# Key stack rows renumbered: dimension times eight plus copy, one transfer per copy

### What is the reference?

```python
def proj(x, W, b):
    y = x @ W.T + b
    return y.reshape(B, -1, HEADS, D_K).transpose(0, 2, 1, 3)
qh, kh, vh = (proj(q, Wq, bq), proj(k, Wk, bk), proj(v, Wv, bv))
scores = jnp.abs(jnp.einsum('bhsd,bhtd->bhst', qh, kh) / math.sqrt(D_K))
attn = jax.nn.softmax(scores, axis=-1)
out = jnp.einsum('bhst,bhtd->bhsd', attn, vh)
```

### What was edited?

The rows of the stack are renumbered to dimension times eight plus copy. One transfer now carries both halves of the heads of one copy: it reads 2888 contiguous bytes on each of 128 partitions and writes partitions s, s+8, s+16 and so on, so that a layer has 8 transfers. They are issued in the order of `STACK_ORDER`. The query parts change their order to head, dimension, copy, and each reader is adapted. The wait for the key parts moves into the helper (for layer 3 it now stands behind the wait for the last scores of layer 2).

```diff
--- before.py
+++ after.py
@@ -47,6 +47,7 @@
 Q_PART = (0, 0, 0, 1, 1, 1, 2, 2)
 K_PART = (0, 1, 2, 0, 1, 2, 0, 1)
 STACK = len(Q_PART)
+STACK_ORDER = (0, 4, 1, 5, 2, 6, 3, 7)
 SLOTS3_WIDTH = NB * E * GROUPS * GROUP
 
 OVER = 6
@@ -284,8 +285,12 @@
 
     M.kT0 = parts_over("keys_high", 8 * NB * CE)[:, :].rearrange("p (m t) -> p m t", m=8)
     keys = sb("keys", [128, 8 * NB * CE])
-    M.kstack = keys[0:16 * STACK, 0:8 * NB * C].bitcast(BF16).rearrange("p (h t) -> p h t", h=HEADS)
+    def stack_in(home):
+
+        return home[0:16 * STACK, 0:8 * NB * C].bitcast(BF16).rearrange("p (h x) -> p h x", h=8)
+
     M.slot.append(keys[:, 0:SLOT_WIDTH])
+    M.kstack = [None] + [stack_in(keys)] * 3
 
     moved = parts_over("slots_and_moved", SLOTS3_WIDTH + NB * E * S + 4 * NB * D)
     M.slots = moved[0:S, 0:SLOTS3_WIDTH].rearrange("p (b e g c) -> p b e g c", b=NB, e=E, g=GROUPS)
@@ -326,7 +331,7 @@
 
     M.ctx_high = parts_over("ctx_high", KD * NB * CE)[:, :].rearrange("p (k b t) -> p k b t", k=KD, b=NB)
     parts = sb("query_parts_or_active", [128, KD * NB * CE])
-    M.qparts = parts[0:S, 0:HEADS * STACK * 16 // 2].bitcast(BF16).rearrange("p (h n d) -> p h n d", h=HEADS, n=STACK)
+    M.qparts = parts[0:S, 0:HEADS * STACK * 16 // 2].bitcast(BF16).rearrange("p (h d n) -> p h d n", h=HEADS, n=STACK)
     M.places = parts[0:S, 0:NB * PAIR_SLOTS].rearrange("p (b n) -> p b n", b=NB)
     M.answers = parts[:, 0:GROUPS * D].rearrange("p (q d) -> p q d", q=GROUPS)
     M.ident16 = sb("ident16", [128, 128], BF16)
@@ -538,12 +543,12 @@
         n = slot_number(e)
         sp.dma_start(M.slot[n][:, 0:2 * KD * H_OF[3]], A["experts3"][e]).then_inc(M.slot_loaded[n], 16)
 
-    def stack_keys():
-
-        for s in range(STACK):
-            for m in range(KD):
-                sp.dma_start(M.kstack[16 * s:16 * s + 16, 8 * m:8 * m + 8, :], M.kparts[:, K_PART[s], m, :])\
-                    .then_inc(M.k_stacked, 16)
+    def stack_keys(L):
+
+        sp.wait_ge(M.k_parts.sem, M.k_parts.at(str(L)))
+        for s in STACK_ORDER:
+            sp.dma_start(M.kstack[L][s:16 * STACK:STACK, :, :], M.kparts[:, K_PART[s], :, :].rearrange("p m t -> p (m t)"))\
+                .then_inc(M.k_stacked, 16)
 
     def load_small(names):
         for name, shape, dt, same in small_loads():
@@ -580,8 +585,7 @@
     sp.wait_ge(M.filled.sem, M.filled.at("out0.1"))
     for half in range(2):
         load_half(0, 2, half)
-    sp.wait_ge(M.k_parts.sem, M.k_parts.at("1"))
-    stack_keys()
+    stack_keys(1)
 
     def wait_pass(L, p):
         wait_copied(sp, M, L, p)
@@ -603,8 +607,7 @@
     load("cos", M.cos, A["cos"])
     load("sin", M.sin, A["sin"])
 
-    sp.wait_ge(M.k_parts.sem, M.k_parts.at("2"))
-    stack_keys()
+    stack_keys(2)
     for p in range(2):
         wait_pass(1, p)
         for half in range(2):
@@ -612,9 +615,8 @@
     wait_quad(sp, M, 1, PASSES[1] - 1, QUADS - 1)
     load("matrices_3", M.wset[1][:, :], A["matrices3"])
 
-    sp.wait_ge(M.k_parts.sem, M.k_parts.at("3"))
     sp.wait_ge(M.filled.sem, M.filled.at(f"s2.{HEADS_ALL - 1}"))
-    stack_keys()
+    stack_keys(3)
     for p in range(2):
         wait_pass(2, p)
         for half in range(2):
@@ -738,7 +740,7 @@
         out = bank(M, name)[0:16 * STACK, 0:8 * S // 2].bitcast(BF16)
         for j in range(8):
             h = half * 8 + j
-            op = pe.transpose(out[:, j * S:(j + 1) * S], M.qparts[:, h, :, :].rearrange("p n d -> p (n d)"), M.ident16[0:S, 0:S])
+            op = pe.transpose(out[:, j * S:(j + 1) * S], M.qparts[:, h, :, :].rearrange("p d n -> p (d n)"), M.ident16[0:S, 0:S])
         op.then_inc(M.filled.sem, M.filled.one(name))
 
     def first_values(which):
@@ -759,7 +761,8 @@
             k = [buf[:, h // 2, b * CE:(b + 1) * CE] for buf in (M.kT0, M.kT0_low)]
             split_products(name, bank(M, name)[0:S, 0:CE], [(*q, *k)])
         else:
-            l, r = M.qstack[:, h, b * S:(b + 1) * S], M.kstack[:, h, b * C:(b + 1) * C]
+            start = (h // 8 * NB + b) * C
+            l, r = M.qstack[:, h, b * S:(b + 1) * S], M.kstack[L][:, h % 8, start:start + C]
             fill(name, [(bank(M, name)[0:S, 0:C], l, r, True, True)])
 
     def turn_probs(L, hh):
@@ -823,7 +826,7 @@
             keep_busy(BUSY_PHASE)
             for name, _ in stack_units(L, 0):
                 empty(name)
-            pe.wait_ge(M.k_stacked, 16 * STACK * KD * L)
+            pe.wait_ge(M.k_stacked, 16 * STACK * L)
         for hh in range(AHEAD):
             scores(L, hh)
         if L == 0:
@@ -1383,8 +1386,8 @@
         act.wait_ge(before.sem, before.at((L, b)))
         heads = slice(b * HEADS, (b + 1) * HEADS)
         s = [n for n in range(STACK) if Q_PART[n] == which]
-        act.activation(M.qparts[:, :, s[0]:s[-1] + 1, :],
-                       M.q.rearrange("p (h d) -> p h d", d=16)[:, heads, :].unsqueeze(2).broadcast_to([S, HEADS, len(s), 16]),
+        act.activation(M.qparts[:, :, :, s[0]:s[-1] + 1],
+                       M.q.rearrange("p (h d) -> p h d", d=16)[:, heads, :].unsqueeze(3).broadcast_to([S, HEADS, 16, len(s)]),
                        ACT.Copy).then_inc(after.sem, after.one((L, b)))
 
     def mixture_with_slots():
@@ -1677,7 +1680,7 @@
 
         own = query_heads(M.q, b)
         dve.wait_ge(M.q_split["high"].sem, M.q_split["high"].at((L, b)))
-        dve.tensor_tensor(own, own, M.qparts[:, :, Q_PART.index(0), :], ALU.subtract)\
+        dve.tensor_tensor(own, own, M.qparts[:, :, :, Q_PART.index(0)], ALU.subtract)\
             .then_inc(M.q_split["rest"].sem, M.q_split["rest"].one((L, b)))
 
     def query_low(L, b):
@@ -1686,10 +1689,10 @@
         low, groups = Q_PART.index(2), Q_PART.count(2)
 
         def copies(ap):
-            return ap.unsqueeze(2).broadcast_to([S, HEADS, groups, 16])
-
-        dve.tensor_tensor(M.qparts[:, :, low:low + groups, :], copies(query_heads(M.q, b)),
-                          copies(M.qparts[:, :, Q_PART.index(1), :]), ALU.subtract).then_inc(M.q_split["low"].sem, M.q_split["low"].one((L, b)))
+            return ap.unsqueeze(3).broadcast_to([S, HEADS, 16, groups])
+
+        dve.tensor_tensor(M.qparts[:, :, :, low:low + groups], copies(query_heads(M.q, b)),
+                          copies(M.qparts[:, :, :, Q_PART.index(1)]), ALU.subtract).then_inc(M.q_split["low"].sem, M.q_split["low"].one((L, b)))
 
     def all_queries(L):
```

### Where does the old version spend its time?

How to read it: one execution, slowest core, us unless ns; L and a number is a source line. 1 busy time by engine, 2 the same in 40 slices (tenths; PEclk the granted TensorE clock), 3 DMA queues, 4 the chain that set the end, 5 groups by cost and what they waited for, 6 DMA issues and landing times.

```text
span 560.2 us, 11829 instructions; the slowest of 8 cores (544.4 to 560.2 us)
## 1 busy us (share of the span) xinstructions
PE 484.4 (86%) x4544; PEld 328.9 (59%) x4544; DVE 318.3 (57%) x862; ACT 249.5 (45%) x645; POOL 85.3 (15%) x70
## 2 busy tenths in 40 slices
PE   2999999889989998996778797898959799997695
PEld 2988878553324776775623366677525348775552
DVE  3768757178434458771575347665636456764522
ACT  3531545216534247672123324765525443865221
POOL 0401870032000056120230000023100000000000
PEclk9999999868878888586777898999979999999699
DMA  7720032997999910000059984003994978005070
GB/s 189 219 90 4 6 99 56 310 310 83 112 319 326 315 36 2 1 2 1 0 65 114 306 276 149 3 2 44 112 241 173 350 265 310 1 2 197 30 288 29
DMA packets 17483, 76.13 MB, mean 136 GB/s; under 512 B 3904, under 2 KB 11409, under 8 KB 13076
## 3 DMA queue, kind: packets, MB, share of 16 engines
q1 hardware_dynamic: 17428, 75.38, 49.5%
HBM read 66.30 MB, written 0.20 MB: 119 GB/s over the span
## 4 chain that ended last, share of the span: by engine, by line
PE 71%; DVE 9%; issue 7%; DMA 6%; ACT 5%; DVEq 2%; ACTq 0%; SPq 0%
PE ring L664 31%; PE ring L679 13%; PE wide L791 7%; PE wide L962 6%; DMA expert_weights<-in_experts 5%; PE wide L817 3%; PE ring L986 3%; PE wide L810 2%; PE ring L962 2%; DVEq L1932 2%; DVE queries_or_hidden L1537 1%; DMA expert_weights<-in_wk 1%; PE ring L911 1%; DVE negmax L1529 1%; PE ring L741 1%
## 5 line engine op out<-in xcount | busy, mean ns | idle before, releaser
L679 PE MATMUL ring<-ident,weights 100*121 100x100 f32 x384 | 68.8, 291 | 8.0 <-ACT weights L1207 7.9
L1154 ACT ACTIVATE queries_or_hidden<-ring 128x256 f32<-128x256 f32 (+4 forms) x83 | 36.3, 441 | 82.4 <-PE ring L664 63.5
L679 PEld LDWEIGHTS ring<-ident,weights 100*121 100x121 f32 x384 | 57.3, 197 | 16.4 <-ACT weights L1207 12.1
L1537 DVE COPY queries_or_hidden<-ring 121x300 f32<-121x300 f32 x96 | 44.5, 463 | 32.5 <-PE ring L679 27.1
L1529 DVE TENSOR_REDUCE negmax<-ring 100x1 f32<-100x361 f32 x96 | 49.0, 524 | 11.5 <-PE ring L664 11.2
L1207 ACT ACTIVATE weights<-scores_kept,negmax 100x361 f32<-100x361 f32 x64 | 38.0, 594 | 36.5 <-DVE negmax L1526 32.8
L817 PE MATMUL wide<-ident 128*128 128x112 bf16 x424 | 43.2, 231 | 0.0
L1207 ACT ACTIVATE weights<-ring,negmax 100x361 f32<-100x361 f32 x64 | 35.9, 564 | 15.1 <-DVE negmax L1529 15.1
L664 PE MATMUL ring<-wide_values,queries_or_hidden 128*32 128x256 f32 x480 | 38.3, 439 | 3.0 <-issue 3.0
L1912 DVE COPY wide_values<-expert_weights 128x512 f32 x78 | 36.0, 514 | 8.0 <-issue 4.5
L791 PE MATMUL wide<-queries_or_hidden,values 121*32 121x100 f32 x576 | 37.4, 270 | 2.8 <-ACT queries_or_hidden L1154 1.4
(11 more groups left out here) (312 smaller groups left out, 939.5 us busy)
## 6 DMA issues: line engine op xcount, KB each, us to landing
expert_weights<-in_experts SPq DMA_DIRECT2D x18, 2048.0 KB, 13.5
expert_weights<-in_experts SPq DMA_DIRECT2D x8, 1536.0 KB, 18.8
keys<-key_parts SPq DMA_DIRECT2D x48, 180.5 KB, 12.1
matrices<-in_matrices SPq DMA_DIRECT2D x2, 1280.0 KB, 10.9
keys<-in_experts SPq DMA_DIRECT2D x1, 2048.0 KB, 8.3
expert_weights<-in_matrices SPq DMA_DIRECT2D x1, 1280.0 KB, 20.8
expert_weights<-in_wk SPq DMA_DIRECT2D x2, 512.0 KB, 7.5
expert_weights<-in_wv SPq DMA_DIRECT2D x2, 512.0 KB, 9.3
```

Source lines behind the costliest of these rows:

```text
L679: op = pe.transpose(o, i, ident[0:rows, 0:rows])
L1154: act.activation(dst, src, fn, **kw).then_inc(done.sem, done.one(name))
L1537: dve.tensor_copy(M.probsT[:, hh % 4, :], bank(M, name)[0:KP, 0:KT * S]).then_inc(done.sem, done.one(name))
```

### What were the times without the change?

| what | value |
|---|---|
| median of 3 runs | 556.57 us (556.44 to 571.46) |
| the profiled execution's own time | 561.95 us |
| its span, slowest core | 560.2 us |
| PE, DVE, ACT, POOL busy | 484.4, 318.3, 249.5, 85.3 us |
| share of the last chain: PE, DVE, issue, DMA, ACT | 71%, 9%, 7%, 6%, 5% |
| key stack transfers | 48 of 180.5 KB, median 12.1 us from issue to landing |
| DMA packets | 17483; under 512 B 3904, under 2 KB 11409, under 8 KB 13076 |
| SyncE issuing a stack (three stacks) | 11.36, 10.36, 10.96 us, from 129.42, 285.83 and 386.59 us |
| granted TensorE clock, 157 to 161 us and 302 to 306 us | 0.55, 0.50 |

### What was expected?

TensorE was taken to carry most of the chain, with pauses beside the key stacks. Pauses (7 to 9 us) and slow clock (2 to 3) would save 10 us: 556.6 - 10 = 546.5 us, range 537 to 556.

### What happened to the run time?

New time over old: 0.9646, so faster.

| | before | after |
|---|---|---|
| median | 557.12 us (556.44 to 571.46) | 537.57 us (536.33 to 538.77) |
| profiled execution, its own time and its span | 561.95, 560.2 us | 537.72, 535.9 us |
| mean span of the eight cores | 551.4 us | 531.6 us |

The kernel is faster: ratio 0.9646, 95% interval 0.9618 to 0.9674. Now and then an execution takes some per cent longer at a lower granted clock, as the one of 571.46 us; the ratios leave such slow runs out.

A forecast was written before the change was run, and what follows sets the result against it.

The forecast's parts named there:

- The price is in the pauses, not in the stack's landing: Beside the key stacks: no engine waits for stacked keys; TensorE pauses 13.9 us in all, read as full DMA queues delaying instructions.
- If the cost is mostly one per packet, a stack takes about 13 us: Key-stack transfers: with half the packets at double size, each stack takes about 13 us in place of 26.
- Half to two thirds of the pauses go, 7 to 9 us: TensorE's pauses beside the three stacks: with half the crowded DMA time, 7 to 9 us of 13.9 disappear.
- The slow clock behind the pauses, 2 to 3 us: After the stacks' pauses: granted clock of 0.50 to 0.55 costs time, of which 2 to 3 us would be regained.
- Fewer issues on SyncE bring little: SyncE's queue: 8 transfers issued for 16 only bring forward loads that TensorE hardly waits for.
- The strided query copies cost under 1 us in total: ScalarE's 843 ns query copies, now written with a stride: work per element stays, so under 1 us is added in total.

### Why was the prediction right, and where its reasons were not?

The measured time, 537.57 us, lies in the range of 537 to 556 us, at its very edge, and 9 us below the 546.5 us named. The main cause: TensorE waited for its own instructions, whose fetches were held up while the packets of a key stack were queued. Its instructions come in blocks of 256, and its steps over the boundaries between blocks took 18.9 us per core (mean of eight) before. The change writes a stack over spread partitions, which raises its rate from 110 GB/s to between 209 and 225, and these steps fall to 1.6 us.

- **The price is in the pauses, not in the stack's landing: right.** The prediction said that nobody waits for the stacked keys and that TensorE's unexplained pauses beside the stacks, 13.9 us on the chain, are instruction fetches held up by full DMA queues. The trace shows it: on all eight cores every one of these pauses stands at a boundary between blocks, and ends 1.3 to 2.0 us after the end of the fetch for it. In the two pauses looked at closely, under the first and the third stack, that fetch started 9.9 and 11.1 us after the boundary before. With only the second stack limited to two transfers in flight, that stack took 32.0 us in place of 26.8, its pauses went, and the kernel ran in 548.4 us beside 554.3 us. The prediction counted VectorE among the engines held up; at the third pause its idle time of 5.3 us ended with a matmul of TensorE, for which it waited, so it was not held up itself.
  The Trainium skill, "Runtime: NRT & Kernel Launch", "Instruction fetch mechanics", says that instructions are refilled in 16 KiB blocks of 256 over a DMA queue that the sequencer drives, and calls the cost mostly hidden. By the blocks of 256 the trace agrees; in the hidden cost the kernel before differs, with up to 6.75 us at one boundary.
- **"If the cost is mostly one per packet, a stack takes about 13 us": the number was right by luck, the reason wrong.** This is the step that failed. With the partitions spread and the packets left at 1444 bytes, a stack took 14 to 15 us and the kernel 536.5 us; with packets of 2888 bytes into 16 adjacent partitions it took 26 us and the kernel 559.2 us, both beside 557.9 us for the kernel before. The packet's size is worth some 1 us of a stack and nothing that the kernel's time shows; the spread, which the prediction named only beside it, is worth the rest. The profile before had the hint: 111 GB/s with full engines where the loads behind the stack, which write 128 partitions, ran at 429.
  The Trainium skill, "SBUF — State Buffer", "Door 1: The DMA port swizzle (why `[64,N]` ≈ `[32,N]`)", gives a DMA about 27 GB/s for each port that its partitions reach, about 109 for partitions 0 to 15 and 218 for eight ports; by its formula every eighth partition reaches eight. The measured 110 and 209 to 225 GB/s agree, the latter within 5%.
- **"Half to two thirds of the pauses go, 7 to 9 us": too small.** The steps over the block boundaries fell by 17.3 us per core. A pause does not shrink in step with the stack: it is only what the fetch takes beyond the work left in the block, and so it is gone before the delay is. Under the first stack the slowest core of before reached the end of its block 10.4 us after the boundary, while the fetch started 9.9 us after it and took 1.9 us, and TensorE went on 1.9 us later still: a pause of 3.3 us. After the change the fetch started 5.1 us after the boundary and took 1.1 us, the block lasted 8.8 us, and there was no pause. Near the end of both kernels a fetch that starts 10 to 12 us after its boundary costs nothing, since that block lasts 20 us. The chain of one core also showed less (13.9 us) than the mean of the eight.
- **The slow clock behind the pauses, 2 to 3 us: right in kind, probably too small.** Before, the granted clock was 0.50 for 5 us behind the third pause; after, it is 1.00 in that stretch. On the mean of the eight cores 19.8 us were gained; 17.3 are pauses and 3.6 were lost on the queries, so some 6 us are left (17.3 - 3.6 + 6.1 = 19.8), give or take 2 us, by which the mean span of the kernel before differs between sets of runs (551.4 and 549.3 us). The mean granted clock rose from 0.913 to 0.926; what was missing to full clock fell from 48 us (0.087 x 551.4) to 39 us (0.074 x 531.6), which would cover them. With only the second stack limited to two transfers in flight, TensorE's time around that stack fell by 8.2 us, 6.5 of them its pauses, so at most 1.7 us go to the clock there. At that rate all three stacks give some 4.5 us, an estimate; the rest of the 6 us stays open.
- **Fewer issues on SyncE bring little: right.** With 16 transfers per layer kept, the kernel was as fast.
- **The strided query copies cost under 1 us in total: wrong.** ScalarE's copy went from 843 to 1346 ns and one subtraction of VectorE from 426 to 621 ns; two copies and that subtraction stand ahead of the first scores of each layer, 1.2 us, 3.6 us in three layers. The new order put alone into the kernel before made it 1.0076 times as long (1.0033 to 1.012), 1.8 to 6.7 us. "Work per element stays" was an assumption that no row bore out.

So the time lies within the range partly by luck: the stack's rate came out as forecast for another reason, and two misses, pauses too small by 8 to 10 us and queries too cheap by 3, partly cancelled.

### What carries over to other kernels?

Find TensorE's "issue" pauses by their position in its queue: if they repeat at multiples of one block, count what is queued on the DMA engines at that moment, and shorten it, by a faster transfer or by fewer in flight. Judge a copy within SBUF by its rate at full DMA engines against the best rate in the same trace; here a quarter of it, over 16 adjacent partitions, asked for spread partitions, and larger packets did not help. Pacing a transfer in the middle of a queue also delays all behind it: with all three stacks limited to two transfers in flight the same pauses went and nothing was won (558.5 us beside 557.9), since TensorE's waits for expert weights rose from 3.9 to 23.0 us on the slowest core.

### What did the runs show of the hardware that was not expected?

- Under the third stack the DMA engines were busy 0.38 to 0.48 of the time with two transfers in flight into 16 adjacent partitions, and moved 92 to 95 GB/s; with all sixteen queued they were busy all the time and moved 111. The queue's depth bought 17 to 21% of rate, and the steps over TensorE's block boundaries took 18.9 us per core with it and 1.5 without.
- ScalarE's copy of 100x768 elements took 1.6 times as long (843 to 1346 ns) when its bf16 results went out three in a row with a pitch of eight elements instead of 48 in a row. VectorE's subtraction that writes two in a row with the same pitch stayed at 692 and 693 ns.
- Alternating the transfers' start partition (0, 4, 1, 5, ...) made a stack about 1.5 us shorter than the order 0, 1, 2, ...: it looks as if neighbours in the queue overlap a little. That was seen in the stack's time alone.
